# Moving table and weight loads at the start of a fused FFN, attention, FFN layer on eight cores

### Which function is being tuned?

```python
def _L0_ffn_ref(x, Ws1, Ws2, W1, W2, Wr):
    out_shared = _sq_relu(xf @ Ws1) @ Ws2
    logits = xf @ Wr
    top_vals, top_idx = jax.lax.top_k(logits, TOP_K)
    rw = jax.nn.softmax(top_vals, axis=-1)
    prob = jnp.trunc(jnp.einsum('tk,tke->te', rw, onehot))   # zero unless a weight is 1
    return out_shared + out_routed

def _attention(tokens, Wq, bq, Wk, bk, Wv, bv, Wo, bo, dist_scale):
    S = jnp.einsum('bthd,buhd->btuh', q, k)
    S = S - dist_scale * |u - t|          # the distance table, per head
    S = where(head > u, -inf, S) / sqrt(64)
    return (softmax(S over u) @ v) @ Wo + bo

x = x + 0.5 * ffn(layernorm(x))
h = layernorm(x)
a = layernorm(h + attention(h))
x = x + layernorm(relu(a @ W1 + b1) @ W2 + b2 + a)
x = x + 0.5 * ffn(layernorm(x))
```

### Which lines change?

It changes where loads are issued, and no arithmetic.

- The distance table's input is loaded in eight column pieces by SyncE, right behind the x tiles, in place of one DMA of GpSimd behind Wv; the table is computed in step 16, not 14.
- A one-row sum, its store, and the broadcast load of two gain rows move from the end of phase A to the step of the table.
- The first half of Wq waits for the last turned tile (`tr2[15]`), and is issued just ahead of the second half of Wk, on the same queue, which so waits too.
- The second half of Wq and the weight copies to DRAM are issued after the first K piece's evictions (`tok_k[0]`).

```diff
         wide = self.Y[:, 0:WIDE]
-        twd = s.dma("gpsimd", "wide", wide, self.widea_d)
+        twds = []
+        for j in range(0, WIDE, 496):
+            twds.append(s.dma("sync", "wide%d" % (j // 496), wide[:, j:j + 496], self.widea_d[:, j:j + 496]))
...
             tdp[0] = s.on("scalar", lambda e: e.activation(self.DP[:, :], wide, AF.Exp, bias=self.nmb, scale=self.ac),
-                          wait=[tb, ta, twd])
+                          wait=[tb, ta] + twds)
             self.tok_dp = tdp[0]
+            trw = s.on("vector", lambda e: e.tensor_add(self.XT[0:1, :], self.XT[0:1, :], self.GC[0:1, 0:D]),
+                       wait=[tr1a, tr1b])
+            self.tok_row3 = s.dma("sync", "rc", self.rowc_d, self.XT[0:1, :], wait=[trw])
+            self.tok_gc = s.dma("sync", "gc", self.GC.rearrange("p (r d) -> p r d", r=2),
+                                self.rows_d[4:6, :].unsqueeze(0).broadcast_to([128, 2, D]), wait=[trw])
...
-            if k == 14:
+            if k == 16:
                 table()
             if k - ROW2 - 1 == 11:
-                for j, w in ((2, self.Wk_d), (3, self.Wq_d)):
-                    self.tok_ring[j] = s.dma("gpsimd", "r%d" % j, as8(self.slot(j)), piece(w, 0, 0),
-                                             wait=x_left[4 + 2 * j] + x_left[5 + 2 * j])
+                self.tok_ring[2] = s.dma("gpsimd", "r2", as8(self.slot(2)), piece(self.Wk_d, 0, 0),
+                                         wait=x_left[8] + x_left[9])
             if k - ROW2 - 1 == 15:
+
+                self.tok_ring[3] = s.dma("gpsimd", "r3", as8(self.slot(3)), piece(self.Wq_d, 0, 0),
+                                         wait=x_left[10] + x_left[11] + [tr2[15]])
                 self.tok_wk1 = s.dma("gpsimd", "wk1", as8(self.HT[:, :]), piece(self.Wk_d, 0, 1),
                                      wait=x_left[12] + x_left[13])
...
+        for tq in range(4):
+            for _ in self.proj(s, "k", 0, tq):
+                pass
+        for _ in self.proj(s, "q", 0, 0):
+            pass
+
+        s.on("gpsimd", lambda e: e.nop(), wait=[self.tok_k[0]], inc=False)
         self.ring_load(s, self.tok_v_pe)
...
         for i, (name, dst, src) in enumerate(order):
             wc[name] = s.dma("gpsimd", "c%d" % (i % 2), dst, src)
         self.ring_load(s, self.tok_v_pe)
-        for tq in range(4):
-            for _ in self.proj(s, "k", 0, tq):
-                pass
-        for _ in self.proj(s, "q", 0, 0):
-            pass
```

More of the change, by code:

```diff
@@ L598, in phase_a @@
         self.tok_qz = s.on("gpsimd", lambda e: e.memset(self.QP[:, 0:2048], 0.0), wait=x_left[14] + x_left[15])
-        trw = s.on("vector", lambda e: e.tensor_add(self.XT[0:1, :], self.XT[0:1, :], self.GC[0:1, 0:D]),
-                   wait=[tr1a, tr1b])
-        self.tok_row3 = s.dma("sync", "rc", self.rowc_d, self.XT[0:1, :], wait=[trw])
         self.tok_gb = s.dma("sync", "gb", self.GB, self.rowc_d.broadcast_to([128, D]),
                             wait=[self.tok_row3] + x_left[15])
-        self.tok_gc = s.dma("sync", "gc", self.GC.rearrange("p (r d) -> p r d", r=2),
-                            self.rows_d[4:6, :].unsqueeze(0).broadcast_to([128, 2, D]), wait=[trw])
         self.tr2 = tr2
@@ L1160, in phase_b @@
         self.tok_wc = wc
+        for tq in range(4):
[4 more added lines that the diff above has]
+        s.on("gpsimd", lambda e: e.nop(), wait=[self.tok_k[0]], inc=False)
         self.ring_load(s, self.tok_v_pe)
-        n = 0
         order = [("wo%d" % dh, as8(self.wcWo[dh]), piece(self.Wo_d, 0, dh)) for dh in range(2)]
```

### What does the profiler show before the change?

The page is one execution under the profiler, slowest core; times in us unless marked ns, Lnnn a source line. Parts: engine busy times, 40 slices in busy tenths (PEclk is TensorE's granted clock), DMA queues, the critical chain, the costliest instruction groups (busy, mean ns, idle before and its releaser), DMA issues.

```text
span 1471.2 us, 20223 instructions; the slowest of 8 cores (1447.5 to 1471.2 us)
## 1 busy us (share of the span) xinstructions
PE 1302.5 (89%) x6452; PEld 609.8 (41%) x6452; DVE 790.7 (54%) x1272; ACT 832.0 (57%) x1157; POOL 38.3 (3%) x68
## 2 busy tenths in 40 slices
PE   3779679999989999998899999988999999779985
PEld 2334224444433544443335444334454444444432
DVE  5745214554467644358585443775834449670074
ACT  4555337777755765765557567555675666512211
POOL 1011100000000000000000000000000000000000
PEclk9989999999999999999999999999999999999997
DMA  9957989999923522214544222146432323674433
GB/s 238 196 125 140 133 121 131 133 116 115 129 75 105 170 75 101 81 73 154 168 132 128 76 96 90 55 161 211 126 115 74 106 76 78 212 224 171 145 130 116
DMA packets 115214, 187.64 MB, mean 128 GB/s; under 512 B 55822, under 2 KB 92692, under 8 KB 104088
## 3 DMA queue, kind: packets, MB, share of 16 engines
q1 hardware_dynamic: 86536, 154.74, 34.8%
q0 software_dynamic: 28560, 31.45, 17.8%
HBM read 178.86 MB, written 45.09 MB: 152 GB/s over the span
## 4 chain that ended last, share of the span: by engine, by line
PE 70%; DMA 8%; DVE 8%; ACT 6%; issue 6%; SPq 2%; DVEq 0%; ACTq 0%; POOL 0%; POOLq 0%
PE PS L243 70%; DMA Y<-widea 3%; ACT EB L806 2%; DMA HT<-SG 2%; DMA VV<-x 1%; DVE AT L846 1%; DVE EB L812 1%; DMA Y<-SG 1%; DVE Y L1000 1%; DVE sm L224 1%; DVE SG L912 1%; SPq L68 1%; SPq L66 1%; DVE sm L226 1%; ACT RT L842 1%
## 5 line engine op out<-in xcount | busy, mean ns | idle before, releaser
L806 ACT ACTIVATE EB<-PS 128x1024 bf16<-128x1024 f32 x512 | 520.4, 1022 | 323.1 <-PE PS L243 319.8
L812 DVE TENSOR_TENSOR EB<-EB,DP 128x1024 bf16<-128x1024 bf16 x512 | 352.5, 690 | 423.2 <-ACT EB L806 421.8
L243 PE MATMUL PS<-RG,H 128*128 128x512 bf16 x1280 | 314.3, 387 | 28.0 <-ACT H L1033 8.9
L243 PE MATMUL PS<-EB,VV 128*128 128x512 bf16 x1024 | 309.6, 384 | 22.1 <-DVE AT L846 19.1
L243 PE MATMUL PS<-HT,RG 128*128 128x256 bf16 (+1 forms) x1536 | 289.0, 334 | 29.7 <-DMA HT<-SG 13.1
L243 PE MATMUL PS<-QP,KT 128*128 128x512 bf16 x1024 | 309.5, 384 | 5.4 <-ACT EB L806 3.8
L243 PEld LDWEIGHTS PS<-HT,RG 128*128 128x128 bf16 x1536 | 153.3, 100 | 151.5 <-issue 39.0
L243 PEld LDWEIGHTS PS<-RG,H 128*128 128x128 bf16 x1280 | 125.8, 99 | 187.8 <-issue 46.0
L243 PEld LDWEIGHTS PS<-QP,KT 128*128 128x128 bf16 x1024 | 100.4, 99 | 132.0 <-issue 16.1
L243 PEld LDWEIGHTS PS<-EB,VV 128*128 128x128 bf16 x1024 | 96.9, 99 | 139.6 <-issue 47.1
L1033 ACT ACTIVATE H<-PS,sm 128x512 bf16<-128x512 f32 (+1 forms) x160 | 94.8, 599 | 72.6 <-PE PS L243 72.0
(11 more groups left out here) (124 smaller groups left out, 826.1 us busy)
## 6 DMA issues: line engine op xcount, KB each, us to landing
RG<-wcW SPq DMA_DIRECT2D x64, 1024.0 KB, 4.9
RG<-wcWo SPq DMA_DIRECT2D x8, 1024.0 KB, 11.3
wcW<-W1a POOLq DMA_DIRECT2D x8, 1024.0 KB, 22.7
wcW<-W2a POOLq DMA_DIRECT2D x8, 1024.0 KB, 19.8
Y<-x1sp SPq DMA_DIRECT2D x16, 512.0 KB, 4.1
XT<-x1sp SPq DMA_DIRECT2D x16, 512.0 KB, 4.6
RG<-wcS SPq DMA_DIRECT2D x8, 1024.0 KB, 6.7
out<-Y SPq DMA_DIRECT2D x16, 512.0 KB, 3.6
```

The costliest lines, as they stand in the source:

```text
L243: return s.on("tensor", lambda e: e.matmul(out, lhsT, rhs, start=first, stop=last, skip_group_check=True), wait=wait, inc=inc)
L806: te = s.on("scalar", lambda e: e.activation(eb, po, AF.Exp, bias=-12.0, scale=1.0), wait=[tm, self.e_free[k], self.tok_consts])
L812: self.tok_p[k] = s.on("vector", lambda e: e.tensor_tensor(eb3, eb3, dp, ALU.mult), wait=[te, self.tok_dp])
```

### What were the times without the change?

| what | value |
|---|---|
| time, median of 3 runs | 1472.01 us (1470.12 to 1521.51) |
| profiled execution's own time | 1472.74 us |
| its span (slowest core, core 7) | 1471.2 us |
| spans of the eight cores | 1447.5 to 1471.2 us |
| PE busy, share of the span | 1302.5 us, 89% |
| ACT busy, DVE busy | 832.0 us (57%), 790.7 us (54%) |
| PE busy in 60 to 80, 160 to 180, 180 to 200 us | 6.55, 8.83, 12.27 of 20 us |
| DMA share in 40 to 60, 60 to 80, 140 to 160, 160 to 180 us | 1.12, 1.23, 1.36, 1.32 |

### Did it help?

Change in run time: -1.5%.

The changed kernel took 1449.15 us (median of five runs, 1446.81 to 1655.12), the kernel before 1470.12 us in the same five rounds (1466.79 to 1521.51). The ratio is 0.9853, with a 95% interval of 0.9829 to 0.9877: faster by 1.5%, about 21 us. In some runs of these kernels, here and in the experiments, one die ran at a lower granted clock and took longer; ratios, intervals and profiles leave such runs out, the medians of the time don't.

A forecast was written before the change was run, and what follows sets the result against it. Phase B keeps TensorE nearly full, so gains in the first 210 us should shift the end equally. 15.5 + 14 + 3 - 3 = 29.5 us gave 1442.5; 1.5 us added for other cores made 1444 us, range 1431 to 1460.

The forecast's parts named there:

- First term: Early phase: TensorE's wait behind the table's activation falls to 3 us, gaining 14 us, plus 1.5 us from the clock.
- The fear that spills and transposes would pile up: SyncE's queue, first wait: spills and transposes now queue behind the table's loads; 3 us of wait were left for the first wait.
- Second term: Last V tiles: deferring Wq and Wk frees the transposes, winning 11.4 us of waits and 3.0 us of slower batches: 14 us.
- Third and fourth terms: After the branch: half of TensorE's 6.25 us wait for the first K eviction goes, 3 us; late Wq costs 3 us.
- The forecast's slower case: Table's loads block SyncE's queue, the first wait stays, Wq comes 15 us late: about 1477 us; slower by over 2%, chance 0.03.
- 1.5 us taken off: Whole kernel: 1.5 us added to the time because other cores had smaller waits and another may be slowest afterwards.

### Why was the prediction right in direction and range, and where it was off?

Forecast were 1444 us (1431 to 1460), a gain of 28 us, and most likely a change within 2%; measured were 1449.15 us, ratio 0.9853, a gain of 21 us.

**Main cause.** The distance table's input no longer stops ScalarE and, behind it, TensorE. With the table's load and step put back, the rest of the change kept, the activation waited 10.1 to 15.7 us for its input on every core, and the first attention exponential came at 190.7 us on the mean of the cores in place of 178.7. That is 12.0 of the 20.9 us by which the exponential moved forward. In the kernel's time it is about 10 of 22 us: 1459.17 and 1461.72 us, against 1473.17 for the kernel before and 1450.78 for the changed kernel without GpSimd's wait, all timed together. Second comes the deferral of Wq, and of the half of Wk behind it on the queue: with both loaded early again, 5.0 us of the 20.9 are lost, and the kernel takes 1457.84 us, ratio 0.9903 (0.9871 to 0.9936) against 0.9853 (0.9829 to 0.9877). GpSimd's wait before the copies brings nothing that can be measured: without it 1450.78 us, ratio 0.9852. The first two leave 3.9 us. They lie in the one-row work and its 1024 KB load of gain rows, moved away from the branch, or in what the parts do together, and weren't separated. What is on record points to the load: the kernel before with only the table's part and this one-row work changed had its first exponential at 182.6 us, 17.0 earlier than before, of which 5.4 us were won behind the last V eviction, where the table's part alone changes little (18.3 us from there to the exponential with the table put back, 19.0 with it changed). That the load of the gain rows is the cause there is argued, not shown.

**First term, 15.5 us for the wait on the table's input and the slow clock behind it: right for the core it was read from.** From core 7 before to core 5 after, the slowest cores of the two profiles, the first V eviction moved from 95.0 to 80.6 us, 14.4; on the mean of the cores it moved 12.6. The fear that spills and transposes would pile up behind the table's eight loads hardly came true: the first transpose held SyncE for 5.9 to 7.6 us over the cores, against 3.5 to 4.8 with the input on GpSimd's queue, but the second for 1.6 to 4.1 against 10.1 to 16.3.

**Not seen: each half of the table's part nearly suffices.** The earlier load alone (table still in step 14) brings the exponential to 181.7 us, the later step alone (load still GpSimd's) to 181.4, both to 178.7, neither to 190.7. The gains don't add: 9.0 and 9.3 apart, 12.0 together. The kernel's time doesn't tell the three apart (ratios 0.9854, 0.9858 and 0.9853). After the load alone, what is left isn't a wait for data but the 3.69 us activation in a step in which TensorE has nothing else to do (3.81 us idle). After the later step alone, ScalarE waits 3.3 to 10.1 us for a staging buffer, whose transpose lands right behind the late input.

**Second term, 14 us for the waits of the last V tiles for transposes: right mechanism, right for one core, double for the mean.** From the first to the last V eviction core 7 had taken 93.8 us and core 5 then took 80.5, so 13.3 were won; the mean went from 86.7 to 79.4, 7.3. Early again, Wq's first half and the half of Wk brought the waits for transposes back (8.2 and 1.9 us on one core) and the stretch to 89.1.

**Third and fourth terms, plus 3 us for TensorE's wait at the first K eviction and minus 3 us for a late Wq: the sum was near, the reasons were wrong.** Wq was expected to need 18.7 us, as before, and to be late by 3 us; it landed after 9.7 to 11.6 us, and no projection waited for it. Of TensorE's wait for ScalarE's first K eviction (6.25 us on core 7) 0 to 0.5 us are left, but the time has moved to TensorE's first instruction after the branch: 4.2 to 6.7 us of idle there in place of 1.5 to 3.1. The forecast named this, "the deferred loads now run into the branch", and priced it too low: with Wq and Wk early the stretch from the last V eviction to the first K eviction took 5.0 us on the mean, with both deferred 10.3. The copies, which the forecast held partly to blame for the late eviction, weren't seen to be: issued as early as before beside an early Wq, they gave 5.9 us, against 9.5 in the kernel before. All in all the stretch from the last V eviction to the first exponential fell from 20.1 to 19.0 us on the mean. The forecast's slower case, 1477 us, isn't worked out from its terms, and nothing of it was seen.

**The step that failed: a sum from the slowest core, carried to the time of the kernel with 1.5 us taken off.** On the cores compared, the first exponential moved from 210.5 to 179.8 us, by 30.7, against 29.5 forecast. But core 7 had been the worst case of the stretch of V tiles (93.8 us; the others 81.4 to 91.1) and, with core 5 (6.24 us), of the wait at the first K eviction. The other cores had started the attention at 191.2 to 204.8 us and had less to win, 20.9 on the mean of all; now one of them sets the end. Besides, what follows the first exponential took 1260.7 us on core 7 before and 1266.7 on core 5 after. Over the cores this rest was 1254.1 to 1264.5 us before and 1258.1 to 1266.7 after: the 6.0 us are mostly another core, and 2.8 on the mean, whose cause stays open (the six other kernels, which all start the attention earlier than the kernel before, lie at 1260.3 to 1262.7). 30.7 less 6.0 is the 24.7 us between the two spans. That the mean is the better measure shows in other runs too: timed together, seven runs of the kernel before and four of the changed kernel without GpSimd's wait lie 21.7 us apart in the mean span of the cores and 22.6 us in the time. The forecast took 1.5 us off the sum for this; about 8 were needed.

### What carries over to other kernels?

Where the metric is the slowest of several cores, size each wait on every core and not on the slowest alone: here the mean gain was 20.9 us, the slowest core's 30.7, and the time fell by 21. An activation that waits for a late load can be helped by an earlier load or a later place in the order; here either gave three quarters of it (9.0 and 9.3 of 12.0 us), and the later place was better because TensorE had other work there. Loads that are moved out of the way of one thing may run into another: look at what is in flight at the new place, above all at a branch.

### What did the runs show of the hardware?

- A branch over code that isn't run took longer while DMAs were under way. From the last V eviction to the first K eviction behind it: 5.0 us on the mean with the DMA engines nearly idle (share 0.03 to 0.06 over the cores), 10.3 us with two 1024 KB weight loads in flight (share 0.70 to 1.03). The kernel before fits in, with 9.5 us at 0.86 to 1.03. Why the branch takes longer, no run shows. The clock was low after the standstill of 5.22 us: the first 16 matmuls took 5.78 us, against 3.61 after one of 1.40 us.
- A transpose issued by SyncE is held up by loads that GpSimd issued: one transpose held SyncE for 16.29 us at 63.67 us, while Wv and the table's input were loading on GpSimd's queue (landed at 77.7 and 82.6 us), for 3.97 us at 63.84 us, with the input just landed by way of SyncE's queue (62.8) and Wv about to (67.9), and for 1.22 us at 139.41 us, with no weight load under way. The Trainium skill, page "DMA: Bandwidth & Descriptors", section "Issuing engines are not separate DMA queues", says that DMAs of all issuing engines run on the same 16 DMA engines and interleave. The traces agree that they share the engines, by these three numbers; how the packets interleave isn't shown by them.
- Eight loads of 248 KB on SyncE's queue kept it issuing for 23.70 us, and each landed 24.0 to 30.8 us after its issue, so that the whole input was there at 62.8 us (changed kernel, core 5). As one GpSimd load of 1984 KB behind Wv it landed 46.0 to 52.9 us after an issue near 30 us, at 77.3 to 82.6 us (core 7 of the two kernels with that load put back).
